# A language-model tower on one core: where the last attention back stage runs, and how the score banks are used

### What is the reference?

```python
h = tok_ref(x, ...)                                  # (8, 512, 512)
h = h + attn(layernorm(h), w_qkv, w_proj)            # 16 heads of 32, causal, quantized linear layers
h = h + ffn(layernorm(h), ...)

def attn(x, w_qkv, w_proj):
    q, k, v = split(bitlinear(x, w_qkv))
    a = softmax(where(causal, q @ k.T * DH ** -0.5, NEG))
    return bitlinear(a @ v, w_proj)

def ffn(xf, ...):
    top_logits, top_idx = top_k(xf @ gate_w, 2)      # 8 experts, 2 of them per token
    routed = sum over the two of gate * (gelu(xf @ w1[e] + b1[e]) @ w2[e] + b2[e])
    shared = gelu(xf @ shared_w1 + shared_b1) @ shared_w2 + shared_b2
    return routed + shared
```

### Which lines change?

The back stage of the last sequence is called from within the first shared turn, step by step on each engine. The loads, maxima and splits of the shared weights are called in the half steps of the last sequence; the memory that they use is now kept over both phases. Score units of one PSUM bank alternate: two heads together where they fit into one bank, one head each where they don't, so 12 units of a group in place of 8. In the last shared turn the ranks come ahead of the products, and the positions and the placing of tokens stand at other points.

```diff
-            scores_at(B, 0, 0, True)
-            for hs in range(1, 32):
-                if hs == 1:
-                    scores_at(B, 0, 1, True)
-                    finish(0)
-                back_at(B - 1, hs, True)
-                if hs == 9:
-                    finish(1)
+            for q in range(2):
+                scores_at(B, 0, q, True)
...
+                    if not front:
+                        weights_at(hs)
...
+        def units(k, q, long):
+            first = k // NT * UNITS + ((0, 4, 8, 10) if long == 0 else (0, 2, 4, 8))[k % NT]
+            if k % NT in (long, long + 1):
+                return [(first + 2 * q + e, [2 * q + e]) for e in range(2)]
+            return [(first + q, [2 * q, 2 * q + 1])]
...
@@ block.gpsimd
+            def weights_at(hs):
+                if hs == 12:
+                    pool.wait_ge(kept.sems["max_ready"], 1)
+                    nc.gpsimd.partition_all_reduce(kept.wall[:, :], kept.wmax[:, :], P,
+                                                   bass.bass_isa.ReduceOp.max).then_inc(kept.sems["all_max"], 1)
...
@@ block.scalar
-                until(act, s2_ready, b, 2 * k + q + 1)
-                nc.scalar.activation(pT[:, k % 2, 2 * q:2 * q + 2, 0:w], ps_s2[:, :, 0:w], ACT.Exp,
-                                     scale=escale[:, 0:1]).then_inc(p_ready[0], 1)
+                for u, heads in units(k, q, 0):
+                    until(act, s2_ready, b, u + 1)
+                    nc.scalar.activation(pT[:, k % 2, heads[0]:heads[-1] + 1, 0:w],
+                                         ps_s2[:, u % 2, 0:len(heads) * w].rearrange("p (e n) -> p e n", n=w), ACT.Exp,
+                                         scale=escale[:, 0:1]).then_inc(p_ready[0], 1)
...
@@ block.vector
-                until(dve, s1_ready, b, 8 * g + 2 * i + q + 1)
-                nc.vector.tensor_reduce(mx[:, g % 2, i, 2 * q:2 * q + 2], ps_s1[:, :, 0:(i + 1) * P], axis=AX,
-                                        op=ALU.max).then_inc(s1_read[0], 1)
+                w = (i + 1) * P
+                for u, heads in units(NT * g + i, q, 2):
+                    until(dve, s1_ready, b, u + 1)
+                    nc.vector.tensor_reduce(mx[:, g % 2, i, heads[0]:heads[-1] + 1],
+                                            ps_s1[:, u % 2, 0:len(heads) * w].rearrange("p (e n) -> p e n", n=w), axis=AX,
+                                            op=ALU.max).then_inc(s1_read[0], 1)
...
@@ block.tensor, maxima pass (the transposed pass likewise, on ps_s2 and p_ready)
-                if not (at_start(b) and g == 0 and i == 0 and q == 0):
-                    until(pe, s1_read, b, 8 * g + 2 * i + q)
+                w = (i + 1) * P
+                for u, heads in units(NT * g + i, q, 2):
+                    if not at_start(b) or u >= 2:
+                        until(pe, s1_read, b, u - 1)
+                    for e, j in enumerate(heads):
+                        nc.tensor.matmul(ps_s1[:, u % 2, e * w:(e + 1) * w], QS[0:KPARTS, g, j, i * P:(i + 1) * P],
+                                         KS[0:KPARTS, g, j, 0:w], start=True, stop=False)
...
@@ feed-forward, block.vector, turn(b, first, last)
+                back(2, 3, 4, 5, 6, 7)
                 if first:
                     columns(0)
+                    set_scales()
                     choice(0)
                     biases()
+                if last:
+                    positions()
                 lows(0)
                 gates(b, step, first)
-                if last:
-                    positions()
-                    hi_place(0)
+                back(14)
                 lows(1)
-                lows(2)
+                back(15)
                 gate_pieces(b, step)
+                back(16)
+                lows(2)
+                back(17)
                 lows(3)
+                if last:
+                    hi_place(0)
+                    until(dve, h1_loaded, b, 16)
+                    running(b, 0)
+                    lo_place(0)
+                    running(b, 1)
+                    until(dve, e_loaded, b, 32)
+                    expert_maxima(b, row)
+                    tokens(0)
+                    running(b, 2)
+                    expert_top(b)
+                    running(b, 3)
+                    expert_scales(b, row)
+                    experts()
+                    expert_lows(b, row)
+                    return
...
@@ feed-forward, block.tensor, turn(b, first, last_turn)
+                back(2, 3, 4, 5, 6)
                 if first:
                     columns(0)
                     logits(0)
...
+                if last_turn:
+                    ranks()
                 for f in range(FS):
...
-                    if last_turn and f == 0:
-                        ranks()
+                    back(*((11, 12), (14,), (15,), (16,))[f])
                 if not last_turn:
                     until(pe, lg_read, b, 1)
                     columns(b + 1)
+                back(17)
...
                 for i in range(NT):
-                    if i == 1:
+                    if i == 3 and last_turn:
+                        place(0)
+                    if i == (3 if last_turn else 1):
```

More of the change, by code:

```diff
@@ L55, in build @@
[L55 to L60, removed]
@@ new lines, with __init__, sb, sem @@
+class Kept:
+    def __init__(self, nc, ctx):
+        def sb(name, shape, dt):
+            return ctx.enter_context(nc.sbuf_tensor(name, shape, dt))
+        def sem(name):
+            return ctx.enter_context(nc.semaphore(name))
+        self.banks = ctx.enter_context(nc.psum_tensor("banks", [P, 8, 512], F32))
+        self.big = sb("big", [P, 8704], F32)
+        self.ew = sb("ew", [P, E_, WROW], I32)
+        flat = self.ew[:, :, :].rearrange("p e w -> p (e w)")
+        self.emb_all = flat[:, 0:B * NT * CH].bitcast(F32).rearrange("p (t c) -> p t c", c=CH)
+        self.parts = flat[:, 4096:8192].bitcast(F16).rearrange("p (h w a g n) -> p h w a g n", h=2, w=2, a=2, g=2)
+        self.wstage = flat[:, 4 * WROW:4 * WROW + 8192].bitcast(F32).rearrange("p (k o) -> p k o", k=KT)
+        self.stage_sw1 = flat[:, 0:KT * SH].bitcast(F32).rearrange("p (k n) -> p k n", k=KT)
+        self.stage_sw2 = flat[:, KT * SH:KT * SH + SH // P * C].bitcast(F32).rearrange("p (f n) -> p f n", f=SH // P)
+        self.fhc = sb("fhc", [P, NT, C], F32)
+        self.h = sb("h", [P, NT, PAD + C], F32)
+        self.sw1p = self.fhc[:, :, :].bitcast(F16).rearrange("p k (a n) -> p k a n", a=2)
+        self.sw2p = self.h[:, :, :].rearrange("p r c -> p (r c)")[:, 0:NT * C].bitcast(F16).rearrange(
+            "p (f a n) -> p f a n", f=SH // P, a=2)
+        self.gwp = sb("f_gwp", [P, KT, 2, E_], F16)
+        self.gws = sb("f_gws", [P, KT, E_], F32)
+        self.sb1c = sb("f_sb1c", [P, SH // P], F32)
+        self.wmax, self.wall, self.wpow, self.wup, self.wdown = (sb("f_" + n, [P, 4], F32) for n in (
+            "wmax", "wall", "wpow", "wup", "wdown"))
+        self.ident = sb("ident", [P, P], F32)
+        self.identb = sb("identb", [P, P], BF16)
+        self.identh = sb("identh", [P, P], F16)
+        self.neghalf = sb("neghalf", [P, NT], F32)
+        self.wq = sb("wq", [P, KT, 4 * C], BF16)
+        self.wmean = sb("wmean", [P, 2], F32)
+        self.bk = Rows(sb, "b", self.wstage[:, 2, :].rearrange("p (r c) -> p r c", r=NT))
+        self.den = sb("den", [P, N], F32)
+        self.rden = sb("rden", [P, NT, HG, G], F32)
+        self.x2row = sb("x2row", [P, NT, 2 * HALF], F16)
+        self.sems = {n: sem(n) for n in KEPT_SEMS}
+        self.back = {}
@@ L156, in attention_phase @@
         x2 = wstage[:, 1, :].rearrange("p (r c) -> p r c", r=NT)
-        x2row = sb("x2row", [P, NT, 2 * HALF], F16)
         x2p = x2row[:, :, 0:2 * C].rearrange("p r (a c) -> p r a c", a=2)
[L160 to L165, removed]
+        ps_s1, ps_s2 = banks[:, 0:2, :], banks[:, 2:4, :]
+        ps_o, ps_den, ps_f, ps_b = (banks[:, n, :] for n in range(4, 8))
         ids_loaded = sem("ids_loaded")
@@ L376, in stack @@
                 if not at_start(b):
-                    until(sp, s2_ready, b - 1, 16 * (half + 1))
+                    until(sp, s2_ready, b - 1, 2 * UNITS * (half + 1))
                 for st, w, order in ((QS, 0, (0, 0, 1)), (KS, 1, (0, 1, 0))):
@@ L436, in back_at @@
                                  x2row[:, i, :].bitcast(F32)).then_inc(x2_stored[0], 16)
-            sequences(sp, prepare, load_ahead, maxima_at, scores_at, v_at, q_at, tokens_at, back_at, group_at)
-            until(sp, h1_stored, B - 1, h1_stored[1])
-            until(sp, x2_stored, B - 1, x2_stored[1])
+            kept.back["sp"] = back_at
+            sequences(sp, prepare, weights_at, maxima_at, scores_at, v_at, q_at, tokens_at, back_at, group_at)
+            until(sp, h1_stored, B - 2, h1_stored[1])
+            until(sp, x2_stored, B - 2, x2_stored[1])
         @block.gpsimd
@@ L495, in group_at @@
             def group_at(b, g, back):
```

(98 more changed lines are left out.)

340 lines of the change are left out of this document (163 added, 177 removed).

### What did one profiled run look like?

One profiled execution on the slowest core, in us unless ns is written; L12 is line 12 of the kernel. 1 busy time (PEld: TensorE's weight loads), 2 busy tenths in 40 slices (PEclk: granted clock), 3 DMA queues, 4 the chain that ended last, 5 costly groups with the idle time before them and its releaser, 6 DMA issues. The chain is left out here.

```text
span 1440.0 us, 29602 instructions
## 1 busy us (share of the span) xinstructions
PE 1144.8 (79%) x9888; PEld 639.3 (44%) x9937; DVE 898.2 (62%) x1851; ACT 753.7 (52%) x1212; POOL 424.7 (29%) x547
## 2 busy tenths in 40 slices
PE   3348788888888887888877741899999579997996
PEld 1224345354444443444434320444444267775774
DVE  4563466766657666575635333766666877774885
ACT  1525466465674664746635431334334157775774
POOL 4126302203122032131220201110010367765674
PEclk8568999899999999998979865899999789998999
DMA  4061430524405324244142122245335267766773
GB/s 154 29 175 37 113 104 17 178 74 103 131 32 155 111 69 134 62 132 133 28 137 75 54 96 94 96 140 197 134 117 184 68 173 235 247 197 181 234 243 123
DMA packets 85020, 179.88 MB, mean 125 GB/s; under 512 B 11617, under 2 KB 34401, under 8 KB 81892
## 3 DMA queue, kind: packets, MB, share of 16 engines
q1 hardware_dynamic: 66260, 117.84, 26.8%
q0 software_dynamic: 18704, 61.33, 13.7%
HBM read 110.57 MB, written 71.63 MB: 127 GB/s over the span
## 5 line engine op out<-in xcount | busy, mean ns | idle before, releaser
L850 DVE TENSOR_REDUCE mx<-ps_s 128x2 f32<-128x256 f32 (+3 forms) x256 | 209.6, 819 | 141.5 <-PE ps_s L1024 140.5
L652 ACT ACTIVATE pT<-ps_s,escale 128x1024 f32<-128x1024 f32 (+3 forms) x256 | 203.5, 795 | 177.3 <-PE ps_s L1055 176.5
L1022 PE MATMUL ps_s<-big 96*128 96x384 f16 (+3 forms) x512 | 138.8, 322 | 64.8 <-DVE mx L850 40.4
L1053 PE MATMUL ps_s<-big 101*128 101x256 f16 (+3 forms) x512 | 138.6, 322 | 41.1 <-DMA big<-mT 21.2
L482 POOL TENSOR_TENSOR parts<-qk,parts 128x512 f16<-128x512 f32 x64 | 74.5, 1164 | 200.8 <-ACT parts L612 200.7
L2086 PE MATMUL f_ps<-f_xgT,big 128*128 128x128 f16 x1872 | 122.8, 224 | 10.0 <-ACT f_xgT L1581 7.8
L1918 DVE COPY big<-f_ew 128x1024 int32 (+1 forms) x156 | 109.9, 707 | 24.8 <-issue 13.1
L2086 PEld LDWEIGHTS f_ps<-f_xgT,big 128*128 128x128 f16 x1872 | 112.9, 101 | 11.1 <-issue 10.7
L2098 PE MATMUL f_ps<-big,f_gp 128*128 128x512 f16 x468 | 115.5, 383 | 0.9 <-DVE f_gp L1924 0.9
L1022 PEld LDWEIGHTS ps_s<-big 96*128 96x128 f16 x512 | 52.0, 103 | 138.7 <-DVE mx L850 73.4
L1024 PE MATMUL ps_s<-maskb,identb 128*128 128x128 bf16 x512 | 108.6, 231 | 0.0
(11 more groups left out here) (303 smaller groups left out, 2122.5 us busy)
## 6 DMA issues: line engine op xcount, KB each, us to landing
big<-qk_rows SPq DMA_DIRECT2D x96, 256.0 KB, 5.2
qk_rows<-parts SPq DMA_DIRECT2D x64, 256.0 KB, 5.6
token_rows<-x2row SPq DMA_DIRECT2D x32, 264.0 KB, 2.1
token_rows<-f_ring SPq DMA_DIRECT2D x8, 1056.0 KB, 5.2
h_rows<-h SPq DMA_DIRECT2D x8, 1024.0 KB, 4.4
wstage<-h_rows SPq DMA_DIRECT2D x8, 1024.0 KB, 8.1
h_rows<-wstage SPq DMA_DIRECT2D x32, 256.0 KB, 4.3
f_ring<-token_rows SPq DMA_DIRECT2D x8, 1024.0 KB, 6.8
```

The source lines that it names most:

```text
L652: nc.scalar.activation(pT[:, k % 2, 2 * q:2 * q + 2, 0:w], ps_s2[:, :, 0:w], ACT.Exp, scale=escale[:, 0:1]).then_inc(p_ready[0], 1)
L850: nc.vector.tensor_reduce(mx[:, g % 2, i, 2 * q:2 * q + 2], ps_s1[:, :, 0:(i + 1) * P], axis=AX, op=ALU.max).then_inc(s1_read[0], 1)
L1022: nc.tensor.matmul(ps_s1[:, e, 0:(i + 1) * P], QS[0:KPARTS, g, j, i * P:(i + 1) * P], KS[0:KPARTS, g, j, 0:(i + 1) * P], start=True, stop= ...
L1053: nc.tensor.matmul(ps_s2[:, e, 0:w], KS[0:KPARTS + MROWS, g, j, s * P:(s + 1) * P], QS[0:KPARTS + MROWS, g, j, s * P:N], start=True, stop= ...
```

### How fast was the old version?

| What | Before |
|---|---|
| Median time of 3 runs | 1443.7 us |
| Profiled execution: its own time, its span | 1441.87 us, 1440.0 us |
| TensorE matmul busy | 1144.8 us (79%) |
| VectorE busy | 898.2 us (62%) |
| ScalarE busy | 753.7 us (52%) |
| GpSimd busy | 424.7 us (29%) |
| Mean granted TensorE clock | 0.902 |

### What was predicted before the run?

The prediction named TensorE as the bound only for the shared turns between, and none for the whole kernel. Its terms, 45 - 3 + 11 + 15 = 68 us less, gave 1376 us, between 1345 and 1405.

### What happened to the run time?

New time over old: 0.9589, so faster.

The kernel takes 1384.71 us (median of 4 runs, 1382.92 to 1386.41) against 1444.58 us before: a ratio of 0.9589, 95% interval 0.9557 to 0.9621, or 59.9 us less. Timed again in a later job it took 1379.29 us against 1439.11 us, a ratio of 0.9582 (0.9555 to 0.9609).

What follows compares the result with a forecast made beforehand.

Steps and rivals of the forecast that it cites:

- the seam: Between the last sequence's scores and the second shared turn: successor starts near 894 instead of 939, 45 us less.
- A step of that estimate: First shared turn: constants still late, VectorE with some 20 us of back steps beside 20 us of turn work, 50 us.
- The split inside the last sequence: Splitting the shared weights inside the last sequence costs perhaps 3 us, since no front stage runs there.
- The banks' 15 us: Alternating score banks removes a third of TensorE's 48 us of waits for VectorE's maxima and ScalarE's exponentials: 15 us.
- The strongest way to the slower side: Extra score reads lengthen each sequence by 9 us, first turn lasts as long as the old gap: 1500 us; slower 0.03.
- The last turn: Last shared turn: positions ahead of the store wait and tokens placed and split earlier save 11 us.
- The forecast's first half: Last shared turn: positions ahead of the wait for the store save about 6 us.
- Its second half: Last shared turn: tokens placed ahead of the last down product and split save about 5 us more.
- The turns between: The seven shared turns between are bound by TensorE and stay unchanged.

### Why was the prediction right, and where its parts were not?

The forecast was 1376 us in a range of 1345 to 1405, from 45 us at the seam between attention and the shared turns, 11 us in the last shared turn, 15 us from alternating score banks, less 3 us for splitting the shared weights inside the last sequence. Measured: 1384.71 us against 1444.58, 59.9 us less in place of 68.

**The main cause is the seam.** Between the end of the last sequence and the second shared turn the kernel before spent 97.3 us; the kernel after spends 55.1, so 42.2 of 58.9 us of span come from there, against the 45 forecast. TensorE had stood nearly idle in that stretch, with 8.18 us of work between 860 and 900, because three serial pieces followed each other: the last sequence's back stage, the split of the shared weights with GpSimd's constants, and the first shared turn. With the back stage put ahead of the first turn in one piece, and nothing else changed, the seam grew by 18 us to 73.0 us and the kernel took 1407.14 us. In that serial seam TensorE was busy 47.2 us for the same products, at a mean granted clock of 0.72, in place of 42.7 us at 0.85, so up to 4.5 of the 18 us are slower products and the rest is waiting. With the split put behind the last scores alone the seam grew by 9.3 us, though the kernel's 1385.86 us are hardly more, since the last sequence shrank by 3 us. With both it was 80.6 us and the kernel took 1408.52 us, against 1379.29 us for the changed kernel in the same job. The rest, 16.7 us to the 97.3 of before, is a difference and no run isolates it; there the start of the second phase lay behind the back stage, with GpSimd's all-reduce at 892.22 and its first constant at 899.79, while the changed kernel has that constant at 836.70. From the last back step to the first turn's transposed activations (its columns) the kernel before took 28.3 us, the one with both parts undone 9.8 us.

**A step of that estimate was wrong, with little effect on its size.** The forecast held that the constants would still come late and that VectorE's 40 us of work would set the first turn's length, 50 us. The work was sized right, 42.4 us busy in the seam:

```profile
835.58:890.64 55.06, 42.73 (x315) 23.85 (x317) 42.44 (x132) 20.82 (x31) 13.47 (x30) 0.85 0.46 162
```

The constants were ready early: VectorE had its scales set at 853.0. VectorE holds only 20.7 of the 55.1 us on the chain of waits, 15.4 of them in the last 20 us. Ahead of that the chain ran through the back stage's normalizing, its rescaling on ScalarE and the transposes behind it, and the first gelu waited behind them, with a 1.28 us table load, until 860.20. VectorE had then idled for only 0.78 us before it could use that gelu, so the two paths were nearly equally long. That the size came out within 3 us in spite of this is in part luck. The sum also holds a slip: a start at 842 and a turn of 50 us give 892, not the 894 from which the 45 us were taken.

**The split inside the last sequence cost about 3 us, as forecast.** With it, the last sequence took 79.8 to 80.5 us in four profiles, without it 77.3 and 77.5. Behind the last scores it cost the seam 9.3 us instead. What was not foreseen is that the maxima and the all-reduce hid even there, because VectorE and GpSimd finish the last sequence ahead of TensorE: the all-reduce ran 5.8 us before the sequence's last copy. The pieces did not: they ended 6.7 us after that copy's start, no engine began the next phase before, and the first back step came 6.1 us later than in the changed kernel. VectorE then waited 2.8 us for loads behind GpSimd's constants, which came 17 us after the copy in place of 1.

**The banks' 15 us were not found where they were forecast.** The forecast took a third of 48 us of TensorE's waits for the readers of the score banks, spread over all sequences. With the old banks put back alone the kernel took 1391.96 us, 7 us more than the 1384.71 of the kernel after (by the ratios to the kernel before 14 us, with intervals as wide). But in the six full sequences nothing can be seen: 552.8 us with the old banks, 547.6 to 555.6 us with the new. There the waits for readers fell from 35.9 to 23.4 us, by a third, but those for transfers, which the forecast kept as they were, rose from 30.3 to 36.7 us; the rest, 6 us, is less than the 8 us by which the stretch varies without any change. In the last sequence the old banks took 84.7 us and the new 79.8 and 80.5, but 2.7 to 4.5 us of that are TensorE's longer busy time at a granted clock of 0.80 in place of 0.88 and 0.86, in a single profile, and its idle time there is nearly the same (19.0 us against 18.6 and 17.6). So the alternation is worth 7 us by the timed medians, and where these lie stays open.

That the banks must be handed over at all is a rule that the Trainium skill states ("PSUM — Partial Sum Buffer", section "PSUM bank collisions raise a hardware error"): two engines may not use the same bank and partitions at once, and the hardware does not hold one back. The traces show only that the kernel keeps to it, with TensorE waiting by semaphore for VectorE's and ScalarE's reads (23.5 and 12.4 us in the six full sequences with the old banks); no run here lets two engines collide.

**The strongest way to the slower side did not come about.** It charged 9 us to each sequence for half as many again reads of the banks. VectorE's read by shape (busy us and mean ns after the bar), of two heads in one instruction before, and of one head after:

```profile
L850 DVE TENSOR_REDUCE mx<-ps_s 128x2 f32<-128x1024 f32 x64 | 78.0, 1219 | 30.0 <-PE ps_s L1024 30.0
```

```profile
L927 DVE TENSOR_REDUCE mx<-banks 128x1 f32<-128x512 f32 x128 | 81.8, 679 | 25.2 <-PE banks L1104 24.7
```

Two reads cost VectorE 2 x 679 - 1219 = 139 ns more than one. All 128 extra reads added 217.3 - 209.6 = 7.7 us to VectorE and 223.4 - 203.5 = 19.9 us to ScalarE, over eight sequences, and both engines waited for TensorE's scores for over 125 us still.

**The last turn gave 8 to 12 of the 11 us forecast, in part by another path.** From its first product to the end of the kernel it saved 11.7 us in the profiles (333.3 to 321.6), 7.6 us in the second profile; with the old order put back alone that stretch took 332.7 us again, while the timed difference was only 4 us by medians and 10 by ratios. The forecast's first half held: positions run while the previous store is in flight, and the first down product comes 14.4 us after the turn's first up product in place of 21.5. Its second half, 5 us for placing the tokens earlier, did not: the gathered rows reached TensorE 31.8 us after that product in place of 43.8, but the first routed product had to wait for VectorE, which at that time splits the last expert's weights (2.48 us) and sets one-hots of the second half (L1868, 4.43 us) before it copies the weights (L2016). TensorE's and then VectorE's timeline:

```profile
1091.26 0.61 PE L2180 MATMUL banks<-identh,f_ring 128*128 128x128 f16 x8 [2.44 <-DMA f_ring<-token_rows,f_half_i]
...
1101.12 2.72 PE L2195 MATMUL banks<-bxqT,big 128*128 128x128 f16 x24 [6.12 <-DVE big L2016]
```

```profile
1095.95 4.43 DVE L1868 TENSOR_TENSOR big<-f_lanesb,f_lohi 128x4096 bf16<-128x4096 bf16 x1
```

So of 12 us by which the rows came earlier, 7.1 were left at the first product. The turns between, forecast as unchanged (it counted seven; between the first and the last of eight there are six), took 1.5 us more.

### What carries over to other kernels?

Between two phases, look for the stretch in which every engine is mostly idle and read its chain: work of the ending phase and work of the next one can share it if each engine's program order interleaves them, and here that was worth 18 to 22 us. A wait that is taken away in the middle of a tuned loop can be worth less than its total, because the next wait on the same engine takes part of it back: here 6.4 of 12.5 us. When a stage differs between two kernels, compare TensorE's busy time and granted clock there before its waits, since equal products can take longer. Compare stages by landmarks and profile the unchanged kernel twice: here one stage of 552 us varied by 8 us by itself, more than the effect that was sought in it.

### What did the runs show of the hardware?

**In most of these traces GpSimd stands still ahead of an all-reduce and of the first constant behind it, with no instruction to show for it.** The gap was 9.41 us before the all-reduce and 7.19 us before the iota in the kernel before, and 5.67 us ahead of the all-reduce in the changed kernel, whose iota shows none as it starts with the phase; with the split behind the last scores a gap of 9.47 us ahead of the iota lay on the chain. It does not always show: with the serial back stage and the split behind it the all-reduce began 0.14 us after its input was ready, at the end of 30.18 us without work, and a gap of 6.93 us stood ahead of the iota alone. The Trainium skill, "GPSIMD Engine Reference", section "Instruction dispatch", says that the first call to freshly loaded code costs some 6 us with no visible instruction. The gaps of 5.7 to 9.5 us are of that order, but no run here shows that code loading is what fills them.

**Unchanged work varies with TensorE's granted clock.** Two full sequences of equal work, in the kernel whose weight split was moved behind the last scores and in the kernel after (bounds, length, busy and counts, granted clock, DMA):

```profile
292.34:381.32 88.98, 76.75 (x676) 39.86 (x674) 60.11 (x136) 59.44 (x106) 20.56 (x34) 0.98 0.38 109
```

```profile
477.98:573.29 95.31, 82.35 (x673) 42.78 (x678) 60.34 (x136) 59.70 (x106) 20.56 (x34) 0.91 0.35 101
```

They took 89.0 us at 0.98 of full clock and 95.3 us at 0.91, most others 92 us at 0.94 to 0.96; of the 6.3 us, 5.6 are TensorE's longer busy time, while VectorE's and ScalarE's differ by under 0.3 us. In the last shared turn the second profile of the kernel after shows a single step. TensorE had waited with two products between 1060.7 and 1064.4, and the next 12 products ran at 0.50, the lower of the two levels (1.2 GHz):

```profile
1060.70:1064.40 3.70, 0.37 (x2) 0.14 (x2) 3.53 (x15) 2.69 (x5) 0.00 (x0) 0.83 0.03 9
1064.40:1069.80 5.40, 5.35 (x13) 1.74 (x13) 3.40 (x3) 0.00 (x0) 0.00 (x0) 0.50 0.00 0
```

In the first profile the clock stayed at 1.00 after a like pause (3.6 us, two products), and those 12 products took 2.76 us in place of 5.30: nearly all of the difference between the 41.6 and 44.2 us of that stage.
